# A quantized feed-forward on Trainium2: products with the integer weights, one bank for each scale group, scales put on when the banks are read

**Profile.** The page is one execution under the profiler, slowest core; times in us unless marked ns, Lnnn a source line. Parts: engine busy times, 40 slices in busy tenths (PEclk is TensorE's granted clock), DMA queues, the critical chain, the costliest instruction groups (busy, mean ns, idle before and its releaser), DMA issues.

```text
span 2278.4 us, 34224 instructions
## 1 busy us (share of the span) xinstructions
PE 2171.6 (95%) x11954; PEld 1757.2 (77%) x11954; DVE 1300.4 (57%) x2158; ACT 741.2 (33%) x1428; POOL 788.0 (35%) x723
## 2 busy tenths in 40 slices
PE   8999999998999889998999999999989999999978
PEld 6888888886566567886788888887778888888867
DVE  3454454447889723344454455445686777766765
ACT  2232322233777612222322233222233233333321
POOL 4221222212455455354222222220453434434233
PEclk9999999999999989999999999999999999999999
DMA  4213222212000304211322212321222212222120
GB/s 169 71 60 83 83 54 65 83 29 75 19 20 18 114 23 146 92 55 57 85 53 70 78 55 81 84 61 47 66 70 70 69 47 78 69 69 60 30 77 38
DMA packets 120547, 152.43 MB, mean 67 GB/s; under 512 B 16272, under 2 KB 67984, under 8 KB 119952
## 3 DMA queue, kind: packets, MB, share of 16 engines
q1 hardware_dynamic: 120464, 151.33, 22.9%
HBM read 124.02 MB, written 27.26 MB: 66 GB/s over the span
## 4 chain that ended last, share of the span: by engine, by line
PE 78%; issue 8%; DVE 7%; POOL 5%; ACT 1%; DMA 1%; POOLq 0%; DVEq 0%; ACTq 0%; SPq 0%
PE banks L282 20%; PE banks L284 19%; PE banks L283 19%; PE banks L597 7%; PE banks L640 3%; POOL f_wl L1697 2%; PE banks L1244 1%; PE banks L1251 1%; PE banks L1214 1%; PE banks L1261 1%; PE banks L1280 1%; PE banks L1230 1%; POOL f_il L1705 1%; DVE st L350 1%; DVE X L935 1%
## 5 line engine op out<-in xcount | busy, mean ns | idle before, releaser
L282 PE MATMUL banks<-xTh,wh 128*128 128x512 f32 x1024 | 418.0, 408 | 11.5 <-DVE xTl L1972 7.4
L284 PE MATMUL banks<-xTh,wl 128*128 128x512 f32 x1024 | 404.1, 395 | 0.0
L283 PE MATMUL banks<-xTl,wh 128*128 128x512 f32 x1024 | 403.0, 394 | 0.0
L282 PE MATMUL banks<-woh,oth 128*128 128x512 f32 x768 | 313.3, 408 | 16.2 <-DVE X L935 7.0
L283 PE MATMUL banks<-wol,oth 128*128 128x512 f32 x768 | 301.7, 393 | 0.0
L284 PE MATMUL banks<-woh,otl 128*128 128x512 f32 x768 | 301.5, 393 | 0.0
L1030 POOL TENSOR_TENSOR sc_sb<-sc_sb,rs 128x512 f32<-128x512 f32 x96 | 103.9, 1086 | 551.5 <-DVE rs L889 551.5
L935 DVE TENSOR_TENSOR X<-banks,X 128x512 f32<-128x512 f32 x192 | 132.0, 687 | 271.8 <-PE banks L284 271.0
L732 ACT ACTIVATE q_sb<-banks 128x512 f32<-128x512 f32 x192 | 114.6, 597 | 400.5 <-PE banks L284 400.5
L282 PEld LDWEIGHTS banks<-xTh,wh 128*128 128x128 f32 x1024 | 195.1, 191 | 53.0 <-issue 9.2
L284 PEld LDWEIGHTS banks<-xTh,wl 128*128 128x128 f32 x1024 | 194.5, 190 | 43.5
(11 more groups left out here) (212 smaller groups left out, 3920.6 us busy)
## 6 DMA issues: line engine op xcount, KB each, us to landing
raw<-in_a_in SPq DMA_DIRECT2D x144, 256.0 KB, 2.9
raw<-in_a_out SPq DMA_DIRECT2D x96, 256.0 KB, 2.8
turned<-pq SPq DMA_DIRECT2D x384, 64.0 KB, 1.8
pt<-turned SPq DMA_DIRECT2D x96, 256.0 KB, 2.8
f_q<-in_f_q SPq DMA_DIRECT2D x21, 512.0 KB, 3.8
f_s<-in_f_s SPq DMA_DIRECT2D x21, 512.0 KB, 5.1
X<-in_x SPq DMA_DIRECT2D x1, 2048.0 KB, 10.6
x_craw<-in_ctx SPq DMA_DIRECT2D x8, 256.0 KB, 2.7
```

What stands on the lines that cost most here:

```text
L282: nc.tensor.matmul(out, w_hi, x_hi, start=start, stop=False)
L283: nc.tensor.matmul(out, w_hi, x_lo, start=False, stop=False)
L284: return nc.tensor.matmul(out, w_lo, x_hi, start=False, stop=stop)
```

**Old kernel.**

| | before |
|---|---|
| time, median of 3 | 2286.74 us |
| profiled execution, its time | 2280.18 us |
| its span | 2278.4 us |
| PE (TensorE) busy in the span | 2171.6 us, 95% |
| DVE busy | 1300.4 us, 57% |
| ACT busy | 741.2 us, 33% |
| POOL busy | 788.0 us, 35% |
| share of PE in the chain that ended last | 78% |
| granted TensorE clock, mean | 0.983 |

**Task.**

```python
H, I, G = 512, 1792, 128
def dequant(q, s, g=G):            # q: [out, in] integers in [-8, 7], s: [out, in // g]
    O, In = q.shape
    return (q.reshape(O, In // g, g).astype(s.dtype) * s[:, :, None]).reshape(O, In)
Wg, Wu, Wd = dequant(gate_q, gate_s), dequant(up_q, up_s), dequant(down_q, down_s)
gate_score = silu(einsum('bsh,ih->bsi', x, Wg))
intermediate = gate_score * einsum('bsh,ih->bsi', x, Wu)
ffn = einsum('bsi,hi->bsh', intermediate, Wd)
x = layernorm(x + ffn)
```

**Modification.** Step 0 stays as it was. In steps 1 to 6 the gate and up weights are no longer multiplied by their scales and split. ACT turns the integers into fp32r (`integers`), each group of 128 inputs is two matmuls (integers by the high and by the low part of x) into a bank of its own, eight banks' worth for a unit, in six banks in turn. ACT reads the even groups with the scale as a factor a partition, DVE the odd ones and adds (`parts`), and POOL adds the two pairs (`total`); SiLU and the product with it then read SBUF. The down weights are dequantised and split as before, into two sets of buffers in turn. The down tiles come two after each unit instead of four after every second. The loops of steps 1 to 6 are unrolled on all engines. The scales come by seven small DMAs and one TensorE transpose. The context split is spread over steps 1 to 4, one fourth after unit 3 of each.

```diff
+            f_t = sb("f_t", [P, 2, 4, HALF])
+            f_sr = sb("f_sr", [P, P])
+            f_sc = sb("f_sc", [P, NF * 16])
...
-                    wait(sp, fs["dq"], 3 * (i - 1) + c + 1)
-                    q, s = a["f_q"], a["f_s"]
-                    if isinstance(i, int):
-                        q, s = q[i, c], s[i:i + 1, c].to_broadcast([P, 1024])
+                    if c == 2 or i < 2:
+                        wait(sp, fs["dq"], 3 * i + c - 2 if i < 2 else 4 + i - 1)
                     else:
-                        q = q[bass.ds(i, 1), c].rearrange("o p n -> p (o n)")
-                        s = s[bass.ds(i, 1), c].to_broadcast([P, 1024])
-                    sp.dma_start(f_q[:, c, :], q).then_inc(fs[f"in{c}"], 16)
-                    sp.dma_start(f_s[:, c, :], s).then_inc(fs[f"in{c}"], 16)
+                        wait(sp, fs["whi"], 3 * (i - 1) + c + 1)
+                    sp.dma_start(f_q[:, c, :], a["f_q"][i, c]).then_inc(fs[f"in{c}"], 16)
+                    if c == 2 or i == 0:
+                        sp.dma_start(f_s[:, c, :], a["f_s"][i:i + 1, c].to_broadcast([P, 1024])).then_inc(fs[f"in{c}"], 16)
             sp.wait_ge(xs["k"], 64)
...
+            for i in range(NF):
+                sp.dma_start(f_sr[16 * i:16 * i + 16, :], a["f_s"][i, 0:2].rearrange("m (r o) -> (m r) o", r=8)
+                             ).then_inc(xs["w2"], 16)
...
+        F_BANKS = (0, 1, 2, 3, 6, 7)
+        F_DOWN = ((f_wh[:, 2], f_wl[:, 2]), (f_wl[:, 0], f_wl[:, 1]))
...
+            return pb[F_BANKS[(8 * f_nth(i, u) + p) % 6]]
...
+            def groups(i, u):
+                n, m = u // 2, u % 2
+                cols = slice(n * HALF, (n + 1) * HALF)
+                pe.wait_ge(fs["whi"], 3 * i + m + 1)
+                for p in range(8):
+                    before = 8 * f_nth(i, u) + p - 6
+                    if before >= 0:
+                        pe.wait_ge(*((fs["both"], NT + before // 2 + 1) if p % 2 else (fs["part"], NT + before // 2 + 1)))
+                    elif p == 0:
+                        pe.wait_ge(fs["it"], 4)
+                        pe.wait_ge(fs["dq"], 4)
+                    w = f_gate(m, p // 4, p % 4)
+                    nc.tensor.matmul(f_bank(i, u, p)[:, :], f_wh[:, m, w], xTh[:, p % 4, cols], start=True, stop=False)
+                    nc.tensor.matmul(f_bank(i, u, p)[:, :], f_wh[:, m, w], xTl[:, p % 4, cols], start=False,
+                                     stop=True).then_inc(fs["gu"], 1)
+
...
+            pe.wait_ge(xs["w2"], 32 + 16 * NF)
+            nc.tensor.transpose(pb[7][:, 0:NF * 16], f_sr[0:NF * 16, :], ident[0:NF * 16, 0:NF * 16]).then_inc(fs["gu"], 1)
+            down(0, (0, 1))
...
+            for i in range(1, NF):
+                groups(i, 0)
+                down(i - 1, (2, 3))
+                groups(i, 1)
+                down(i - 1, (4, 5))
+                groups(i, 2)
+                down(i - 1, (6, 7))
+                groups(i, 3)
+                down(i, (0, 1))
...
+            def integers(i, m):
+                act.wait_ge(fs[f"in{m}"], 32 + 16 * i)
+                act.wait_ge(fs["gu"], 3 + m if i == 1 else f_product(i - 1, 2 + m, 7))
+                nc.scalar.activation(f_wh[:, m, :], f_q[:, m, :], ACT.Copy).then_inc(fs["whi"], 1)
+
+            def parts(i, u, js):
+                for j in js:
+                    act.wait_ge(fs["gu"], f_product(i, u, 2 * j))
+                    if j == 0:
+                        act.wait_ge(fs["dq"], 4)
+                        act.wait_ge(fs["it"], 4 * i + u - 1)
+                    nc.scalar.activation(f_part(u, j), f_bank(i, u, 2 * j)[:, :], ACT.Copy,
+                                         scale=f_scale(i, u, j // 2, 2 * (j % 2))).then_inc(fs["part"], 1)
...
+            for i in range(1, NF):
+                for u in range(4):
+                    parts(i, u, (0, 1))
+                    if (i, u) != (1, 0):
+                        high_hidden(i - (u == 0), (u - 1) % 4)
+                    parts(i, u, (2, 3))
+                    silu(i, u)
+                    if u == 0 and i > 1:
+                        integers(i, 1)
+                    if u == 1:
+                        high_weight(act, i, 2)
+                    if u == 3 and i < NF - 1:
+                        integers(i + 1, 0)
+            high_hidden(NF - 1, 3)
...
+            def parts(i, u):
+                for j in range(4):
+                    dve.wait_ge(fs["gu"], f_product(i, u, 2 * j + 1))
+                    dve.wait_ge(fs["part"], NT + 4 * f_nth(i, u) + j + 1)
+                    nc.vector.scalar_tensor_tensor(f_part(u, j), f_bank(i, u, 2 * j + 1)[:, :],
+                                                   f_scale(i, u, j // 2, 2 * (j % 2) + 1), f_part(u, j), ALU.mult,
+                                                   ALU.add).then_inc(fs["both"], 1)
...
+            dve.wait_ge(fs["gu"], 5)
+            nc.vector.tensor_copy(f_sc[:, :], pb[7][:, 0:NF * 16]).then_inc(fs["dq"], 1)
+            dve.wait_ge(fs["dq"], 4)
+            add(0, 0)
+            add(0, 1)
+            for i in range(1, NF):
+                for u in range(4):
+                    parts(i, u)
+                    if u == 0:
+                        dequantise(dve, i, 2)
+                    if u < 3:
+                        add(i - 1, 2 * u + 2)
+                    elif i < NF - 1:
+                        add(i, 0)
+                    hidden(i, u)
+                    if u < 3:
+                        add(i - 1, 2 * u + 3)
+                    elif i < NF - 1:
+                        add(i, 1)
             for t in range(NT):
                 add(NF - 1, t)
...
+            pool.wait_ge(fs["whi"], c + 1 if i == 0 else 3 * i + 3)
+            w_h, w_l = F_DOWN[i % 2] if c == 2 else (f_wh[:, c, :], f_wl[:, c, :])
+            nc.gpsimd.tensor_tensor(w_l, f_w[:, c, :], f32(w_h), ALU.subtract).then_inc(fs["w"], 1)
...
+            def total(i, u, which):
+                pool.wait_ge(fs["both"], NT + 4 * f_nth(i, u) + 2 * which + 2)
+                nc.gpsimd.tensor_tensor(f_part(u, 2 * which), f_part(u, 2 * which), f_part(u, 2 * which + 1),
+                                        ALU.add).then_inc(fs["all"], 1)
+
             pool.wait_ge(xs["out"], NT)
             low_weight(pool, 0, 2)
-            step(0, False, True)
-            split_context(0)
-            split_context(1)
-            with pool.Fori(1, NF - 1) as i:
-                step(i, True, True)
-            step(NF - 1, True, False)
+            for u in range(4):
+                low_hidden(0, u)
+            for i in range(1, NF):
+                for u in range(4):
+                    total(i, u, 0)
+                    total(i, u, 1)
+                    low_hidden(i, u)
+                    if u == 1:
+                        low_weight(pool, i, 2)
+                    if u == 3 and 1 <= i <= KT:
+                        split_context(i - 1)
             for t in range(NT):
                 pool_norm_root(pool, "ffn0", t)
```

More of the change, by code:

```diff
@@ L337, in program @@
             "in0", "in1", "in2", "dq", "whi", "w", "gu", "sg", "it", "ihi", "i", "dn", "add", "cin", "chi", "c")}
+        for n, earlier in (("part", "osq"), ("both", "y"), ("all", "r")):
+            fs[n] = xs[earlier]
         gs = {n: sem("g_" + n) for n in (
@@ L1547, in sp_ffn0, with f_nth, f_bank, f_product @@
             sp.wait_ge(*stage_end("xattn0"))
+            for i in range(NF):
+                sp.dma_start(f_sr[16 * i:16 * i + 16, :], a["f_s"][i, 0:2].rearrange("m (r o) -> (m r) o", r=8)
+                             ).then_inc(xs["w2"], 16)
             sp.dma_start(f_c[:, :, :], a["ctxT"][:, 0:2, :]).then_inc(fs["cin"], 16)
-            sp.wait_ge(fs["c"], 2)
-            sp.dma_start(f_c[:, :, :], a["ctxT"][:, 2:4, :]).then_inc(fs["cin"], 16)
-            with sp.Fori(2, NF) as i:
+            for i in range(2, NF):
                 load(i)
+                if i == 3:
+                    sp.wait_ge(fs["c"], 2)
+                    sp.dma_start(f_c[:, :, :], a["ctxT"][:, 2:4, :]).then_inc(fs["cin"], 16)
         def f_gate(m, which, k):
             return slice((which * KT + k) * P, (which * KT + k + 1) * P)
+        F_BANKS = (0, 1, 2, 3, 6, 7)
+        F_DOWN = ((f_wh[:, 2], f_wl[:, 2]), (f_wl[:, 0], f_wl[:, 1]))
+        def f_nth(i, u):
+            return 4 * (i - 1) + u
+        def f_bank(i, u, p):
+            return pb[F_BANKS[(8 * f_nth(i, u) + p) % 6]]
+        def f_product(i, u, p):
+            return 6 + 8 * f_nth(i, u) + p
+        def f_scale(i, u, which, k):
+            col = 16 * i + 8 * (u % 2) + 4 * which + k
+            return f_sc[:, col:col + 1]
+        def f_part(u, j):
+            return f_t[:, u % 2, j, :]
         def pe_ffn0(pe, first_half):
-            def step(i, units):
+            def first_step(units):
                 for u in units:
                     n, m = u // 2, u % 2
-                    wait(pe, fs["w"], 3 * i + m + 1)
```

(80 more changed lines are left out.)

**Predicted.** PE was taken to set the pace in the first feed-forward: 44 us of matmuls saved, 32 us given back in stalls, leaving 12, plus about 4 us from the context split; 16 to 18 us gained, 2269 us, range 2248 to 2286.

**Effect.** The kernel needs nearly the same time, 0.32% less.

The changed kernel takes 2276.08 us (median of 12 runs, 2270.2 to 2279.16). The kernel before, run again beside it, takes 2282.95 us (median of 12). The ratio is 0.9968, 95% interval 0.9961 to 0.9976: about 7 us, or 0.3%, faster. The profiled execution of the changed kernel took 2275.88 us, with a span of 2274.1 us.

The account below looks back on a forecast made before the run.

Parts of the forecast that it names:

- TensorE sets the pace, 44 us of matmuls go: First feed-forward, steps 1 to 6: gate and up matmuls fall from 576 to 384, 192 x 0.230 = 44 us less.
- Stall of about 4.5 us at unit 1 in four steps, 0.7 in the others: Steps 1 to 6: POOL's long pieces delay totals and SiLU, so PE waits for integers; 4.5 us with a context block.
- About 2.2 us around unit 3, a bank freed late: Each of steps 1 to 6: PE stalls some 2.2 us around unit 3 because a bank is freed late.
- The sum of what is given back, 32 us: Stalls over steps 1 to 6: 4 x 6.8 + 2 x 2.5 = 32 us of the 44 lost again, leaving 12.
- About 4 us back because the context no longer blocks GpSimd in one piece: Spreading the context split frees POOL; PE's one wait of 3.5 us on the hidden tile goes, about 4 us gained.
- The step that failed: Pricing of stalls in steps 1 to 6: 4 x 6.8 + 2 x 2.5 = 32 us, with no term for a lowered clock.
- The way to the other side: POOL's adds and splits 20 to 30% longer beside busier DVE; steps 35 us against 33, kernel about 2295 us; slower: chance 0.11.

**Why the forecast of 2269 us was near in time and not in gain, and which step missed.**

The kernel got 7 us faster although PE has 192 matmuls less, worth 43.6 us at the 0.227 us from start to start. **The main cause of so small a gain: GpSimd's pieces of a context block (4.3 us each, four times) stand ahead of the totals that SiLU needs, each stalls TensorE by 4.8 us, and its clock drops to half behind the stall.** With the context split put back in one piece after step 0, the four steps that have the stall (2 to 5) fell from 138.3 us to 4 x 28.45 us, 24.5 us less; the whole kernel took 2267.5 us, 8.6 us less, as one wait of 14.4 us came into step 1 for it. In the changed kernel itself those four steps take 4.4 us more than the 4 x 33.46 us of before; the whole gain lies in the steps without a block ahead of them and at the edges of the stage.

The forecast of 2269 us was 16 to 18 us under a time of 2286.74 us for the kernel before. Twelve runs beside the changed kernel gave 2282.95 us for it, 3.8 us less, and the gain was 6.9 us, under half of the forecast one. That 2269 and 2276 us lie only 7 us apart is in part luck: the kernel before came out faster, and two misses of the sum, below, have opposite signs.

- **TensorE sets the pace, 44 us of matmuls go: right.** Step 6, with no context block ahead of it, takes 28.5 us against 33.46 us: 5.0 us less, of the 32 x 0.227 = 7.3 us of matmuls that a step loses, with the short waits below taken off.
- **Stall of about 4.5 us at unit 1 in four steps, 0.7 in the others: right.** Measured 4.8 us, four times; 0.55 us in step 6. The way was the forecast one: context block, totals, SiLU, conversion of the integers, TensorE. It is GpSimd's lateness and not the order on ScalarE: with the conversion put ahead of SiLU, the wait of 4.8 us turned into two for banks, 1.93 and 1.33 us, and the kernel took 2276.01 us, the same.
- **About 2.2 us around unit 3, a bank freed late: right in kind, a little large.** Measured 1.36 us, with 0.17 us more for the next integers, six and five times. With the low down weights made in two halves, on top of the one-piece split and the early conversion, the wait of 1.35 us vanished and the kernel went from 2266.06 to 2261.6 us.
- **The sum of what is given back, 32 us: right for the waits.** Counted from matmul start to matmul start, 4 x 4.95 + 6 x 1.52 + 5 x 0.33 + 0.70 = 31.3 us. (The forecast's terms a step, 6.8 and 2.5 us, are not the sums of its parts, 4.5 + 2.2 = 6.7 and 0.7 + 2.2 = 2.9; it comes to 32 or 33 us either way.)
- **About 4 us back because the context no longer blocks GpSimd in one piece: right in kind, too small, and taken from the wrong row.** The 3.5 us wait for the hidden tile is still there; it is one of step 0. What went is the 3.08 us wait for the low down weights behind the one-piece split, and four of 0.54 us, together 6.0 us in starts. Behind the wait of 3.08 us eight matmuls started 0.39 to 0.43 us apart, 1.6 us more, and that went with it.
- **The step that failed: every stall was priced as idle time alone.** The clock was taken as full throughout. Behind the 4.81 us wait of step 2 the matmuls that followed started 0.43 us apart, ten in a row; the granted clock over the four steps was 0.90, 0.90, 0.95 and 0.95, against 1.00 in two steps of the kernel before. With the context split in one piece after step 0 the granted clock of the steps was 1.00 again. Of the 24.5 us that came back there, 17.0 us were waits (4 x 4.25, from 4.95 to 0.70 us in starts) and 7.5 us the clock. It is the largest single part of the 10 us or so by which the forecast gain of 16 to 18 us was too large. The trace of the kernel before had such a drop to read, the one behind its wait of 3.08 us. The Trainium skill, "TensorE: Matmul & The Clock Gate", section "Part 1: The HAM clock gate", has the array at either 1.2 or 2.4 GHz according to how busy it has been; the pitch of 0.43 us against 0.227 us in this trace agrees. Two waits for DVE's adds at the end of the stage, 1.38 and 0.56 us where the kernel before had one of 0.62 us, took 1.3 us more. What is left after these terms and the 3.6 us by which the context term was too small, some 4 us, is small delays that were not separated; a matmul behind a wait starts some 0.1 us late, for one, and half clock behind a wait of 2.76 us in the layer norm at the end of the stage took 0.9 us.
- **The way to the other side (GpSimd's adds and splits 20 to 30% longer beside a busier VectorE, steps of 35 us): wrong but for one piece.** Four steps did take 34.3 to 35.0 us, but by the stalls and the clock. The low hidden part took 1.29 us, less than the 1.47 us of before, the totals 1.33 us, the low down weights 2.40 us against a mean of 2.86 us. Only the low context part stretched, from 2.40 to 3.19 us, and it starts while VectorE multiplies the down weights by their scales (1.40 us). The Trainium skill, "SBUF — State Buffer", section "Who interferes with whom", says that a VectorE instruction with two SBUF inputs contends with a GpSimd instruction that reads SBUF; the trace agrees, since the adds from a bank beside GpSimd left its 1.29 us as they were.

**What to carry to other kernels.**

When work moves off the engine that sets the pace into a chain across three others, look at the longest piece that stands ahead of the chain on any of them: a mean load of 21.8 in 34 us says nothing about it. GpSimd is idle for about 2.5 us in a unit without such a piece. A piece of 4.3 us cost TensorE a wait of 4.8 us, one of 2.40 us, just inside the idle time, still cost 1.36 us, and halves of 1.3 us left waits of at most 0.35 us at those places. So stay well under the idle time. Price a stall of TensorE as the idle time plus the matmuls at half clock behind it; here that was 4.25 us and 1.9 us a step. And moving an instruction ahead of the one that waits did not help here, as the late one also frees banks.

**What was not expected of the hardware.**

- The clock fell behind a single idle stretch of 4.8 us, in step 2 of the changed kernel for 12 intervals between matmul starts that took 5.2 us instead of 2.7 us, and behind one of 3.08 us in the kernel before. Waits of 1.36 us followed by full work left it at 1.00 in steps without a context block. In between, the same wait did either: in the layer norm at the end of the stage a wait of 2.75 us left the clock up in the kernel before, and one of 2.76 us was followed by matmuls 0.42 to 0.43 us apart in the changed kernel. Two waits of 1.93 and 1.33 us within 4.4 us, with two matmuls between them, also brought it down: 0.50 in the six microseconds behind them.
- Reading a 128x512 bank on ACT with a scale a partition took 685 ns (96 times), where SiLU's read of a bank, without one, took 597 ns in the kernel before.
